# Hybrid block on eight cores: attention stacks of bfloat16 parts laid out by on-chip DMAs instead of selection matmuls

## The chip, the cores and the metric

The kernel runs on all eight cores of one Trainium2 chip. Each core takes two of the 16 sequences and never talks to the others. The time is the device time in microseconds of the slowest core; lower is better.

## The reference, cut to what matters

```python
x = x + attn_a(layernorm(x))    # gated linear attention, a scan over T = 256 tokens
x = x + ffn(layernorm(x))       # linear + 8 low-rank experts, the top 2 by softmax
x = x + attn_b(layernorm(x))
x = x + ffn(layernorm(x))       # the same weights again

def attn_b(x):                  # H = 16 heads of D = 8
    q, k = apply_rope(heads(x @ Wq.T + bq)), apply_rope(heads(x @ Wk.T + bk))
    v = heads(x @ Wv.T + bv)
    attn = softmax(einsum('bthd,bshd->bhts', q, k) / sqrt(D))
    return einsum('bhts,bshd->bthd', attn, v) @ Wo.T + bo
```

x is 16 x 256 x 128 in float32. The change touches `attn_b`.

## The kernel before, in words

A core works on two sequences, called streams 0 and 1 (the number behind the point in the names below). Each step of the network is a named step of one engine, and `ORDER` is a table written out for each engine: SyncE, GpSimd, ScalarE, TensorE and VectorE each run their steps in exactly that order, and wait on semaphores inside a step. So an order decides what stands behind a wait. `WARM` says how many fill matmuls on zeros TensorE runs ahead of a step, for stream 0 and stream 1.

Steps `ln1_*` to `x1` are the layer norm and the first attention (seven levels, `scale*`, `keep*`, `lev*`, with gates multiplied up by `tot*`), `ln2_*` and `f1_*` to `x2` the first feed-forward, `ln3_*` to `x3` the second attention, `ln4_*` and `f2_*` to `x4` the second feed-forward.

In the second attention queries and keys are projected (`bq bqs bk bks`), rotated by VectorE (`rope_*`), summed (`rot_*`) and split into three bfloat16 parts that together hold the float32 value: `hi` is the rounded sum, `mid` the rounded remainder, `lo` the rest of it (`hi_*`, `rest_*`, `mid_*`, `lo_*`). The query side of these runs on GpSimd and ScalarE, the key side on VectorE and ScalarE. A product of float32 precision is then the sum of six products of parts. For one matmul to form all six, queries and keys are laid out in stacks: 16 groups of eight rows on the 128 partitions, one group for a dimension of one of two heads, with slots 0 to 5 holding the parts named in `Q_SLOTS` and `K_SLOTS`; slots 6 and 7 are 0 in the queries' stack and 1 in the keys' (the `spare` column), and slot 6 of some groups is later overwritten with the negated row maxima of the scores. A stack is 128 partitions x 8 pairs of heads x 256 tokens, one for queries and one for keys, for each stream.

Before, a stack is built in four steps of two pairs (`stack0` to `stack3`). TensorE (L800) multiplies a 0/1 matrix `select` (loaded at the start, 1,536 KB) with each of the three parts and sums in PSUM: 12 matmuls of 128x256 a step, queries into one bank and keys into another. ScalarE (L509) takes each bank out as bfloat16, 128x512, two evacuations a step. The banks are used again by the next step, so TensorE waits for ScalarE from step to step. In all 96 matmuls and 16 evacuations.

Then for each head TensorE forms the scores (`max0` to `max15`, L824, two banks in turn) and VectorE reads their row maxima (L1181). `shift0` to `shift2` bring the maxima of a group of heads into the queries' stack: GpSimd splits them (L405 to L408), TensorE turns them (L847), ScalarE takes them out (L519), SyncE issues a small DMA (L318). Stream 0's groups are heads 0 to 3, 4 to 7 and 8 to 15; stream 1's are 0 to 7, 8 to 11 and 12 to 15. Only then can `score` of those heads run (L870): the matmul gives scores less their maximum, ScalarE takes the exponential (L528, three banks in turn), four heads at a time go through `av` (L889, 16 matmuls), `take` (L538), and eight at a time through `strips` (L903) and `norm`. `oT`, `wo` and `x3` end the attention of a stream. The maxima of stream 1 stand among the scores of stream 0 in TensorE's order. `clear` is a memset of `p_o` that the first `av` needs.

## Time and profile before

| | |
|---|---|
| device time, median of 3 runs | 106.33 us (105.61 to 106.48) |
| profiled execution, span of its slowest core | 104.2 us |
| spans of the eight cores | 101.5 to 104.2 us |
| TensorE busy | 84.5 us |
| VectorE busy | 65.4 us |
| ScalarE busy | 53.9 us |
| GpSimd busy | 23.7 us |

The profile is of one execution. Its page gives the span from the first to the last instruction of the slowest core and no total of its own; the device times of the runs lie some 1.4 to 2.3 us above that span. In the rows further down, PE is TensorE (PEld its weight loads), DVE VectorE, ACT ScalarE, POOL GpSimd, SP SyncE, and L with a number is a line of the kernel. `<-` in square brackets names what ended the idle time ahead of an instruction. A busy time of TensorE counts pipelined matmuls that overlap.

### The profile page before, as it was taken

Reading aid. Unit: us, or ns where it says so; the run is one execution under the profiler, and the core shown is the slowest. Engines: PE = TensorE matmul, PEld = TensorE weight load, DVE = VectorE, ACT = ScalarE, POOL = GpSimd, SP = SyncE. Lnnn points to the kernel's source line nnn. Section 1 sums busy time; section 2 is a strip of 40 time slices with the busy share of each in tenths; the row PEclk is TensorE's granted clock in tenths of the full one; section 3 lists DMA queues with packets and bytes.
Section 4 is the critical chain, followed back from the end, with each engine's and each line's share of the span. In section 5 each row is a group of like instructions: output and inputs, shape, how many; then the busy total and the mean of one; then the engine's idle time right before and its main releaser. Section 6 shows DMA issues by size and latency. Waiting matters only on the chain.

```text
span 104.2 us, 2048 instructions; the slowest of 8 cores (101.5 to 104.2 us)
## 1 busy us (share of the span) xinstructions
PE 84.5 (81%) x735; PEld 57.5 (55%) x735; DVE 65.4 (63%) x201; ACT 53.9 (52%) x127; POOL 23.7 (23%) x59
## 2 busy tenths in 40 slices
...
DMA packets 1906, 4.01 MB, mean 38 GB/s; under 512 B 168, under 2 KB 1384, under 8 KB 1640
## 3 DMA queue, kind: packets, MB, share of 16 engines
...
q14 instruction: 4, 0.03, 0.1%
...
## 4 chain that ended last, share of the span: by engine, by line
PE 48%; DVE 18%; POOL 6%; issue 6%; ACT 6%; POOLq 1%; DVEq 0%
PE gen L800 8%; PE p_o L889 6%; PE p_max L824 5%; DVE neg_max L1181 5%; ACT prob L528 3%; PE p_o L800 3%; DVE ln_xn L961 3%; POOL ln_rstd L342 3%; POOL tot L374 2%; PE p_score L556 2%; PE p_max L596 2%; PE p_turn L903 2%; DVE x L972 2%; PE p_turn L847 2%; PE p_score L870 1%
## 5 line engine op out<-in xcount | busy, mean ns | idle before, releaser
L1181 DVE TENSOR_REDUCE neg_max<-p_max 128x2 f32<-128x512 f32 x32 | 20.7, 685 | 7.7 <-PE p_max L824 7.6
L528 ACT ACTIVATE prob<-p_score 128x512 f32<-128x512 f32 x22 | 12.1, 594 | 0.0
L824 PE MATMUL p_max<-k_stack,q_stack 64*128 64x256 bf16 x64 | 9.8, 273 | 1.3 <-DVE neg_max L1181 1.1
L342 POOL TENSOR_TENSOR ln_rstd<-ln_v,minus_half 128x2 f32<-128x2 f32 x8 | 6.2, 775 | 20.1 <-DVE ln_v L950 20.0
L889 PE MATMUL p_o<-prob,v_ones 128*9 128x256 f32 x128 | 8.4, 379 | 2.1 <-ACT prob L528 1.9
L469 ACT ACTIVATE gated<-gated 128x256 f32<-128x256 f32 x14 | 5.9, 422 | 4.2 <-DVE gated L1031 2.9
L447 ACT ACTIVATE ln_xn<-ln_xc,ln_rstd 128x128 f32<-128x128 f32 x8 | 3.2, 399 | 8.8 <-POOL ln_rstd L342 8.6
L509 ACT ACTIVATE q_stack<-gen 128x512 bf16<-128x512 f32 x8 | 4.8, 596 | 5.6 <-PE gen L800 5.4
L870 PE MATMUL p_score<-q_stack,k_stack 64*128 64x256 bf16 x44 | 6.8, 272 | 0.5 <-ACT prob L528 0.5
L556 PE MATMUL p_score<-zeros 128*128 128x256 bf16 x46 | 6.8, 273 | 0.0
L405 POOL CAST neg_hi<-neg_max 128x8 bf16<-128x8 f32 (+1 forms) x6 | 1.4, 227 | 23.4 <-DVE neg_max L1181 23.4
L824 PEld LDWEIGHTS p_max<-k_stack,q_stack 64*128 64x128 bf16 x64 | 3.4, 94 | 6.0 <-issue 2.9
L1190 DVE RECIPROCAL rsum<-p_turn 128x16 f32<-128x16 f32 x4 | 1.0, 255 | 8.8 <-PE p_turn L903 8.8
L528 ACT ACTIVATE prob<-gen 128x512 f32<-128x512 f32 x10 | 6.0, 596 | 0.7 <-PE p_score L870 0.6
L556 PE MATMUL gen<-zeros 128*128 128x256 bf16 x31 | 5.3, 336 | 1.1 <-DVE zeros L930 1.1
L889 PEld LDWEIGHTS p_o<-prob,v_ones 128*9 128x9 f32 x128 | 3.0, 89 | 5.6 <-issue 4.0
L538 ACT ACTIVATE o_strip<-p_o 128x256 f32<-128x256 f32 x8 | 3.0, 381 | 4.8 <-PE p_o L889 4.8
L1031 DVE TENSOR_TENSOR gated<-gated,tot 128x256 f32<-128x256 f32 x12 | 5.2, 433 | 0.2
L556 PEld LDWEIGHTS gen<-zeros 128*128 128x128 bf16 x31 | 3.7, 123 | 2.0 <-DVE zeros L930 1.1
L556 PEld LDWEIGHTS p_score<-zeros 128*128 128x128 bf16 x46 | 4.4, 98 | 0.6 <-DVE att_small L1044 0.2
L800 PE MATMUL gen<-rot_q_lo,select 128*128 128x256 bf16 x16 | 4.5, 282 | 0.0
L800 PE MATMUL gen<-rot_q_mid,select 128*128 128x256 bf16 x16 | 4.5, 282 | 0.0
...
## 6 DMA issues: line engine op xcount, KB each, us to landing
select<-in_select SPq DMA_DIRECT2D x1, 1536.0 KB, 13.1
...
x_in<-in_x SPq DMA_DIRECT2D x2, 128.0 KB, 4.9
values<-in_values ACTq DMA_DIRECT2D x1, 256.0 KB, 5.3
out<-x SPq DMA_DIRECT2D x2, 128.0 KB, 2.0
masks<-in_masks SPq DMA_DIRECT2D x1, 128.0 KB, 6.3
q_stack<-shift_rows SPq DMA_DIRECT2D x4, 4.0 KB
```

Of the source, the lines that this page charges most:

```text
L342: pool.tensor_tensor(m["rstd"][:, :], m["v"][:, :], minus_half[:, :], ALU.pow).then_inc(s["rstd_done"].sem, 1)
L447: act.activation(m["xn"][:, 1, :], m["xc"][:, :], ACT.Copy, scale=m["rstd"][:, 1:2]).then_inc(s["xn1_done"].sem, 1)
L469: act.activation(pieces(gated[c][:, n + 1], m, False), pieces(gated[c][:, n], m, False), ACT.Copy).then_inc(carried.of(c), 1)
L509: act.activation(dst[at.c][:, pairs, :], stack_bank[at.c][n][:, 0, :].rearrange("p (i t) -> p i t", i=STACKED), ACT.Identity, bias=bias).t ...
L528: act.activation(prob[:, n % BATCH, :, :], p_score[head % 3][:, 0, :].rearrange("p (a t) -> p a t", a=2), ACT.Exp, scale=float(HD) ** -0.5 ...
L556: pe.matmul(to[:, 0:WARM_COLUMNS], zeros[:, 0:P], zeros[:, 0:WARM_COLUMNS], start=True, stop=True)
L800: mm = pe.matmul(stack_bank[c][n][:, 0, pair * T:(pair + 1) * T], select[:, n, i, STACKED * u + pair, :], rot[t][part][c][:, :], start=i = ...
L824: mm = pe.matmul(p_max[use % 2][:, 0, a * T:(a + 1) * T], q_stack[c][rows, p, a * P:(a + 1) * P], k_stack[c][rows, p, :], start=True, stop ...
L870: mm = pe.matmul(p_score[head % 3][:, 0, s * T:(s + 1) * T], k_stack[c][rows, p, s * P:(s + 1) * P], q_stack[c][rows, p, :], start=True, s ...
L889: mm = pe.matmul(p_o[row:row + HD + 1, 0, 0:T], v_ones[at.c][:, s, head, :], prob[:, head % BATCH, s, :], start=s == 0, stop=s == TILES - 1)
L1031: dve.tensor_tensor(pieces(gated[c][:, n + 1], m, True), pieces(gated[c][:, n], m, True), gate, ALU.mult).then_inc(scaled.of(c), 1)
L1181: dve.tensor_reduce(neg_max[:, at.c, :, half, n // 2], p_max[use % 2][:, 0, :].rearrange("p (a s) -> p a s", a=TILES), X, ALU.max, negate= ...
```

## The change

The stacks are no longer built by matmuls. For each stream and each of the six slots one DMA copies a part of the queries and a part of the keys from their rows into the slot of all 16 groups: 128 KB in pieces of 512 bytes, SBUF to SBUF, from all 128 partitions to the 16 partitions `slot::8`. That is twelve transfers, all issued by SyncE; each waits for its two parts and for the fill. To allow one transfer for both sides the parts lie in one tile and the two stacks in another. Slots 6 and 7 are filled once at the start: two memsets a stream over the whole stacks (0 for queries, two bfloat16 ones in a 32-bit word for keys), on VectorE for stream 0 and on GpSimd for stream 1. `select`, its load and its wait go, with `stack0` to `stack3` on TensorE and ScalarE. The maxima of a stream wait for all six placements (`placed`). All five orders and the numbers of fill matmuls are new.

```diff
+PLACES = dict(enumerate(zip(Q_SLOTS, K_SLOTS)))
+PLACED = 16 * len(PLACES)
-    "sync": """x_load.0 x_load.1 shift0.0 shift1.0 shift2.0 shift0.1 shift1.1 shift2.1 store.0 store.1""",
+    "sync": """x_load.0 x_load.1 place0.0 place1.0 place3.0 place4.0 place2.0 place5.0 place0.1 shift0.0 place1.1 place3.1 place4.1
+place2.1 place5.1 shift1.0 shift2.0 shift0.1 shift1.1 shift2.1 store.0 store.1""",
-    "gpsimd": """ln1_rstd.0 ln1_rstd.1 xb.0 tot1.0 xb.1 tot2.0
...
+    "gpsimd": """fill.1 ln1_rstd.0 ln1_rstd.1 tot1.0 tot2.0
...
-    "scalar": """ln1_norm.0 ln1_xT.0 vo_out.0 ln1_norm.1 q_out.0 tg.0 tk.0 scale1.0
...
-score2.1 score3.1 shift1.1 score4.1 score5.1 score6.1 take0.1 score7.1 ln4_norm.0 score8.1 score9.1 take1.1 shift2.1
-ln4_xT.0 score10.1 score11.1 take2.1 score12.1 score13.1 score14.1 score15.1 f2_exp.0 take3.1
+    "scalar": """ln1_norm.0 ln1_xT.0 vo_out.0 tk.0 tg.0 q_out.0 ln1_norm.1 scale1.0
...
+scale64.1 att.1 f1_ghT_out.0 ln2_norm.1 ln2_xT.1 ln3_norm.0 f1_exp.1 ln3_xT.0 f1_ghT_out.1 hi_q.0 hi_k.0 mid_q.0 mid_k.0
+ln3_norm.1 ln3_xT.1 hi_q.1 hi_k.1 mid_q.1 shift0.0 mid_k.1 score0.0 shift1.0 score1.0
...
+score7.1 take0.1 score8.1 score9.1 ln4_norm.0 shift2.1 take1.1 ln4_xT.0 score10.1 score11.1 score12.1 score13.1
+score14.1 take2.1 score15.1 f2_exp.0 take3.1
-    "tensor": """ln1_T.0 vo.0 q.0 zg.0 zk.0 v.0
...
-f1_out.0 ln2_T.1 f1_routed.1 ln3_T.0 bq.0 bqs.0 bk.0 f1_base.1 f1_ghT.1 bks.0 f1_out.1 bv.0 ln3_T.1 stack0.0 bq.1 bqs.1 bk.1
-bks.1 stack1.0 max0.0 bv.1 max1.0 stack2.0 max2.0 max3.0 stack3.0 max4.0 max5.0 stack0.1 max6.0 shift0.0 max7.0 stack1.1
-max8.0 max9.0 stack2.1 max10.0 shift1.0 max11.0 stack3.1 max12.0 score0.0 max13.0 score1.0 score2.0 max14.0 score3.0 max15.0
+    "tensor": """vo.0 ln1_T.0 zg.0 zk.0 v.0 q.0
...
+f1_base.0 f1_out.0 ln2_T.1 f1_routed.1 ln3_T.0 bq.0 bks.0 bqs.0 bk.0 f1_ghT.1 f1_base.1 f1_out.1 bv.0 ln3_T.1 bq.1 bqs.1
+bk.1 bks.1 max0.0 max1.0 bv.1 max2.0 max3.0 max4.0 max5.0 max6.0 max7.0 shift0.0 max8.0 max9.0 shift1.0 max10.0 max11.0
+score0.0 score1.0 score2.0 max12.0 max13.0 score3.0 max14.0 max15.0 score4.0 score5.0 score6.0 max0.1 av0.0 max1.1
+max2.1 score7.0 shift2.0 max3.1 av1.0
...
+strips1.1 oT.1 wo.1 ln4_T.1 f2_routed.1 f2_ghT.0 f2_base.0 f2_base.1 f2_out.0 f2_ghT.1 f2_out.1""",
...
+rope_q.0 rope_k.0 rot_k.0 x2.1 rest_k.0 ln3_stats.1 ln3_norm.1 lo_k.0 clear.0 bv_out.0 rope_q.1 rope_k.1 max0.0 max1.0
+rot_k.1 max2.0 max3.0 max4.0 max5.0 max6.0 max7.0 rest_k.1 max8.0 max9.0 bv_out.1 lo_k.1 max10.0 max11.0 max12.0 max13.0
...
-    "start": (20, 0), "ln1_T": (8, 2), "lev0": (1, 0), "ln2_T": (14, 3), "lev4": (0, 2), "lev128": (0, 5), "f1_out": (4,
-    1), "f1_routed": (0, 6), "ln3_T": (2, 5), "oT": (0, 1), "wo": (0, 6), "ln4_T": (0, 1), "f2_routed": (0, 6), "f2_ghT":
-    (0, 15), "f2_out": (0, 1), "lev2": (0, 4), "lev32": (0, 1), "lev16": (0, 1),
+    "start": (18, 0), "ln1_T": (0, 1), "q": (0, 4), "lev2": (0, 9), "lev8": (1, 0), "lev128": (1, 1), "y": (0, 3),
+    "ln2_T": (6, 5), "f1_routed": (0, 5), "f1_ghT": (2, 0), "f1_out": (0, 4), "ln3_T": (4, 20), "bq": (1, 1), "bk": (3,
+    0), "bv": (1, 6), "oT": (0, 6), "wo": (0, 1), "ln4_T": (0, 10), "f2_routed": (0, 5), "f2_ghT": (0, 1),
...
+        def fill(engine):
+            def step(at):
+                engine.memset(q_stack[at.c].bitcast(F32), 0.0).then_inc(filled[at.c].sem, 1)
+                engine.memset(k_stack[at.c].bitcast(F32), TWO_ONES).then_inc(filled[at.c].sem, 1)
+            return step
+
+        def place(engine, slot):
+            q_part, k_part = (PARTS.index(part) for part in PLACES[slot])
+            def step(at):
+                both = parts[at.c]
+                engine.wait_ge(filled[at.c].sem, 2)
+                for t, part in zip("qk", PLACES[slot]):
+                    done = {"hi": hi_done, "mid": mid_done, "lo": lo_done}[part]
+                    engine.wait_ge(done[t].sem, at(done[t]))
+                source = bass.AP(tensor=both, offset=q_part * T,
+                                 ap=[[2 * len(PARTS) * T, P], [(len(PARTS) + k_part - q_part) * T, 2], [1, T]])
+                engine.dma_start(stack[at.c][slot::SLOTS, :, :, :], source).then_inc(placed[at.c].sem, 16)
+            return step
...
-                    sp.dma_start(select_bits[:, :], dram["select"]).then_inc(select_loaded.sem, 16)
...
-            for u in range(STACKS):
-                steps[f"stack{u}"] = stack_taken(u)
+            for slot in PLACES:
+                steps[f"place{slot}"] = place(act, slot)
...
+                        pe.wait_ge(placed[c].sem, PLACED)
-                    if n % (2 * STACKED) == 0:
-                        pe.wait_ge(stack_out.sem, at(stack_out, n // STACKED + 2))
...
-                        pe.wait_ge(stack_out.sem, STREAMS * 2 * STACKS)
+                        pe.wait_ge(rot_c["k"].sem, STREAMS)
```

## Rows read from the trace of the kernel before

**Rows 1.** The page: span, and the chain that ended last, by line
```profile
span 104.2 us, 2048 instructions; the slowest of 8 cores (101.5 to 104.2 us)
...
PE gen L800 8%; PE p_o L889 6%; PE p_max L824 5%; DVE neg_max L1181 5%; ACT prob L528 3%; PE p_o L800 3%; DVE ln_xn L961 3%; POOL ln_rstd L342 3%; POOL tot L374 2%; PE p_score L556 2%; PE p_max L596 2%; PE p_turn L903 2%; DVE x L972 2%; PE p_turn L847 2%; PE p_score L870 1%
```

**Rows 2.** Busy time by stretch; columns: stretch, engines busy, TensorE clock, DMA share, GB/s
```profile
47.20:60.00 12.80, 12.80 (x107) 8.39 (x108) 9.35 (x17) 9.51 (x20) 3.30 (x9) 1.00 0.01 3
60.00:87.70 27.70, 22.91 (x248) 10.92 (x244) 15.72 (x34) 21.54 (x47) 3.63 (x14) 1.00 0.01 2
41.20:45.00 3.80, 3.80 (x18) 2.98 (x16) 0.68 (x2) 1.67 (x3) 0.00 (x0) 0.55 0.00 0
95.20:97.40 2.20, 2.20 (x21) 1.94 (x20) 0.30 (x3) 0.81 (x3) 0.00 (x0) 1.00 0.20 60
```

**Rows 3.** Timeline of VectorE; start us, us, engine, line, what [idle before <- releaser]
```profile
4.17 0.48 DVE L943 BATCH_NORM_STATS2 ln_stats<-x_in 128x6 f32<-128x128 f32 x2 [3.17 <-DMA x_in<-in_x]
...
11.93 0.73 DVE L1031 TENSOR_TENSOR gated<-gated,g 128x256 f32<-128x256 f32 x1
...
40.99 0.41 DVE L1152 TENSOR_TENSOR rot_k_lo<-rot_k_rest,rot_k_mid 128x256 bf16<-128x256 f32 x1
...
47.61 0.69 DVE L1181 TENSOR_REDUCE neg_max<-p_max 128x2 f32<-128x512 f32 x1 [1.15 <-PE p_max L824]
...
53.72 0.27 DVE L1162 MEMSET p_o<- 128x256 f32 x1
...
60.31 3.14 DVE L1181 TENSOR_REDUCE neg_max<-p_max 128x2 f32<-128x512 f32 x5 [1.04 <-PE p_max L824]
```

**Rows 4.** Timeline of ScalarE
```profile
9.45 0.40 ACT L447 ACTIVATE ln_xn<-ln_xc,ln_rstd 128x128 f32<-128x128 f32 x1 [1.65 <-POOL ln_rstd L342]
...
37.59 0.42 ACT L436 ACTIVATE rot_k_hi<-rot_k_r 128x256 bf16<-128x256 f32 x1
...
60.57 1.08 ACT L528 ACTIVATE prob<-p_score 128x512 f32<-128x512 f32 x2
...
66.83 0.38 ACT L538 ACTIVATE o_strip<-p_o 128x256 f32<-128x256 f32 x1 [1.25 <-PE p_o L889]
67.35 0.60 ACT L528 ACTIVATE prob<-gen 128x512 f32<-128x512 f32 x1
...
85.29 0.38 ACT L538 ACTIVATE o_strip<-p_o 128x256 f32<-128x256 f32 x1 [1.25 <-PE p_o L889]
...
86.56 1.09 ACT L528 ACTIVATE prob<-p_score 128x512 f32<-128x512 f32 x2
```

**Rows 5.** The chain that ended last, in order of time: start us, us, what
```profile
46.59 0.66 PE p_o L800 x6
```

**Rows 6.** Timeline of TensorE around stream 1's projections
```profile
40.79 0.44 PE L596 MATMUL p_score<-early,ln_xn 128*128 128x128 f32 x2 [2.37 <-DVE ln_xn L961]
...
43.22 1.06 PE L613 MATMUL p_score<-ln_xT,late 128*128 128x256 f32 x2
...
47.18 0.39 PE L824 MATMUL p_max<-k_stack,q_stack 64*128 64x256 bf16 x2
```

**Rows 7.** The page: DMA issues, KB each, us from issue to landing
```profile
select<-in_select SPq DMA_DIRECT2D x1, 1536.0 KB, 13.1
...
values<-in_values ACTq DMA_DIRECT2D x1, 256.0 KB, 5.3
out<-x SPq DMA_DIRECT2D x2, 128.0 KB, 2.0
```

**Rows 8.** Timeline of SyncE, its DMA issues
```profile
0.74 0.96 SPq L302 DMA_DIRECT2D x_in<-in_x  x2
```

**Rows 9.** The line that issues the shift transfers; ns min/median/max
```profile
L318 SPq DMA_DIRECT2D q_stack<-shift_rows x6: 520/523/678, 56.8 to 82.8; - x6
```

**Rows 10.** Timeline of GpSimd
```profile
5.29 0.69 POOL L342 TENSOR_TENSOR ln_rstd<-ln_v,minus_half 128x2 f32<-128x2 f32 x1 [4.31 <-DVE ln_v L950]
...
39.98 0.67 POOL L392 TENSOR_TENSOR rot_q_lo<-rot_q_rest,rot_q_mid 128x256 bf16<-128x256 f32 x1
```

More of the change, by code:

```diff
@@ L75 @@
-score0.1 max10.1 strips1.0 score1.1 score2.1 max11.1 oT.0 score3.1 max12.1 score4.1 wo.0 shift1.1 score5.1 max13.1 score6.1
-max14.1 av0.1 score7.1 max15.1 score8.1 score9.1 av1.1 shift2.1 ln4_T.0 score10.1 score11.1 f2_routed.0 av2.1 score12.1
-score13.1 score14.1 score15.1 strips0.1 av3.1 strips1.1 oT.1 wo.1 f2_ghT.0 f2_base.0 f2_out.0 ln4_T.1 f2_routed.1 f2_ghT.1
-f2_base.1 f2_out.1""",
-    "vector": """ln1_stats.0 ln1_norm.0 ln1_stats.1 ln1_norm.1 g.0 k.0 qm.0 scale1.0 diag.0 keep1.0 scale2.0 v_out.0 scale4.0 keep2.0
@@ L80 @@
-scale8.0 k.1 g.1 scale16.0 keep4.0 qm.1 scale32.0 keep8.0 scale64.0 att.0 diag.1 scale1.1 v_out.1 x1.0 ln2_stats.0 scale2.1
-scale4.1 ln2_norm.0 keep1.1 scale8.1 keep2.1 keep4.1 scale16.1 f1_max.0 scale32.1 keep8.1 f1_rank.0 scale64.1 att.1
-f1_weigh.0 f1_gh.0 x1.1 ln2_stats.1 x2.0 ln2_norm.1 ln3_stats.0 f1_max.1 ln3_norm.0 f1_rank.1 f1_weigh.1 f1_gh.1 rope_q.0
-rope_k.0 rot_k.0 x2.1 ln3_stats.1 rest_k.0 ln3_norm.1 bv_out.0 lo_k.0 rope_q.1 rope_k.1 max0.0 rot_k.1 max1.0 rest_k.1
-max2.0 max3.0 lo_k.1 max4.0 bv_out.1 max5.0 clear.0 max6.0 max7.0 max8.0 max9.0 max10.0 max11.0 max12.0 max13.0 max14.0
@@ new lines @@
+ln3_norm.1 ln3_xT.1 hi_q.1 hi_k.1 mid_q.1 shift0.0 mid_k.1 score0.0 shift1.0 score1.0 score2.0 score3.0 score4.0
+score5.0 score6.0 take0.0 score7.0 shift2.0 take1.0 score8.0 score9.0 score10.0 score11.0 score12.0 score13.0 score14.0
+take2.0 shift0.1 score15.0 take3.0 score0.1 score1.1 score2.1 score3.1 oT_out.0 score4.1 shift1.1 score5.1 score6.1
+score7.1 take0.1 score8.1 score9.1 ln4_norm.0 shift2.1 take1.1 ln4_xT.0 score10.1 score11.1 score12.1 score13.1
+score14.1 take2.1 score15.1 f2_exp.0 take3.1 oT_out.1 ln4_norm.1 ln4_xT.1 f2_exp.1 f2_ghT_out.0 f2_ghT_out.1""",
+    "tensor": """vo.0 ln1_T.0 zg.0 zk.0 v.0 q.0 ln1_T.1 lev0.0 lev1.0 zg.1 zk.1 lev2.0 q.1 lev4.0 v.1 lev8.0 lev0.1 lev16.0 lev32.0
```

99 lines of the change are left out of this document (34 added, 65 removed).

## The prediction

> **What bounds the kernel now.** I read the page first, then the chain of waits, then the busy time by stretch, and last the timelines of VectorE and ScalarE. No engine is full over the whole span, TensorE the nearest with 84.5 us (table of times), so stretches have to be read one by one. The chain's shares by line show where the end is set: building the stacks (L800, into `gen` and `p_o`) holds 8% and 3% of 104.2 us, some 12 us, more than any other line [rows 1]; one piece of it is the six matmuls at 46.59 us, 0.66 us [rows 5]. The stretches say why. From 47.2 to 60.0 us TensorE is busy for 12.8 of 12.8 us, VectorE for 9.4 and ScalarE for 9.5: TensorE alone sets the pace, and the reader sees it in the maxima, which wait for `p_max` (1.04 us before the five at 60.31) [rows 2, 3]. From 60.0 to 87.7 us ScalarE is the fullest, 21.5 of 27.7 us, and its gaps are waits for the values matmuls ahead of a `take` (1.25 us at 66.83 and at 85.29) [rows 2, 4]. The first maximum is read at 47.61 us, the first exponential runs at 60.57 us, the ninth at 67.35 us, the last pair at 86.56 us [rows 3, 4]. Behind the last one lies stream 1's tail, some 16 us to the end of the span.
>
> **The change, part by part.**
>
> *The head.* Today ScalarE has `ln1_norm.1` ahead of `q_out.0`, and waits for stream 1's rows until 9.45 us; then come three evacuations, and `scale1.0` starts on VectorE at 11.93 us [rows 3, 4]. The new order has `tk.0 tg.0 q_out.0` ahead of it. Against that, `vo.0` now stands before `ln1_T.0`, and `values` lands 5.3 us after its issue at about 1.2 us [rows 7], so the transpose comes some 0.6 us later. I replay this as `scale1.0` 1.1 us earlier. From there to 38 us the levels and the first feed-forward are chains over VectorE whose items are the same in a new order; I carry 0.7 us of the 1.1 and keep -1.5 to +0.6 us as bounds. The fills: one VectorE memset of 256 columns took 0.27 us [rows 3], two of 1,024 are at most 2.2 us, inside the 3.17 us for which VectorE waits for `x_in` [rows 3]: nothing. GpSimd's two have no row. At its rate for a two-input operation of 256 columns (0.67 us [rows 10]) they would be 5.4 us and hold up the root at 5.29 us by 1.1 us; at VectorE's rate they end inside its 4.31 us of idle time [rows 10]. I take nothing, since a memset reads nothing, and keep 1.1 in the range. The `select` load that goes (1,536 KB [rows 7]) was last in its queue and its data were used only at 41 us: nothing.
>
> *Placing stream 0.* Of the pieces, `lo_k.0` comes last, at 41.4 us, and `lo_q.0` at 40.65 [rows 3, 10]; less 0.7 that is 40.7. Four of the six transfers are issued by then. The kind of issue: two loads of `x_in`, 128 KB in 512-byte pieces like these, took 0.96 us of SyncE [rows 8], and a shift's SBUF-to-SBUF issue 0.52 us [rows 9]. I take 0.52. The sixth is issued at 41.2. Landing: a store of 128 KB landed 2.0 us after its issue [rows 7]; a store goes to HBM, so I take it as the upper side of a quiet transfer. Landed: 43.2 us. Meanwhile TensorE has no stack between `ln3_T.1` (40.79) and `bq.1` (43.22) [rows 6]: with the four projections at 0.43 us each it is done at 42.7, so the placement comes last. Matmul to read was 0.43 us (47.18 to 47.61 [rows 3, 6]): the first maximum is read at 43.65 instead of 47.61 us, 4.0 us earlier, head included. Bounds of a placement: below, the 0.44 us of all 16 DMA engines that the store's bytes took (0.20 of 2.2 us [rows 2]), which 0.52 of issue hides; above, 1.09 us (the `select` load, 13.1 us for twelve times 128 KB [rows 7]).
>
> *The stretch of maxima.* The five maxima at 60.31 took 3.14 us [rows 3], 0.62 us each with nothing between. The first score comes after `max11.0`, which needs the bank that `max9.0` frees: ten reads are 6.2 us, `rot_k.1` and `rest_k.1` between them 0.8 us (0.41 each [rows 3]), so 50.65 us; with the two matmul pairs and a hand-over the first exponential is at 51.2 instead of 60.57 us. 9.4 us are gained here: the 4.0, and 5.4 because 96 stack matmuls and 16 evacuations (0.6 us and more each) no longer stand among the maxima. Six matmuls of 256 columns were 0.66 us [rows 5], a head's pair 0.22: at its own pace a maximum needs 0.22 us of TensorE in 0.62, so it is VectorE that bounds this stretch then.
>
> *What is late next.* SyncE works in order: `place1.1 place3.1 place4.1 place2.1 place5.1` stand ahead of `shift1.0`. `place2.1` waits for `lo_k.1`, which VectorE runs after `max9.0` and `bv_out.1`: 51.45 us. Two placements later, at 52.5, the shift is issued and lands at 54.5 (2.0 us as for the store). `score4.0` waits for it, and with it the exponentials, which were through with the fourth at 53.2: a new wait of about 1.7 us. `shift2.0` then needs `max15.0` (six more reads, 55.2 us), GpSimd, TensorE behind `av0.0` and again 2.0 us: the ninth exponential is at 60.1 instead of 67.35 us. The head start has shrunk from 9.4 to 7.3 us. Stream 1's placements land by 54.0, ahead of `max0.1` at 55: hidden.
>
> *From the ninth exponential on.* 24 exponentials and six takes follow, 20.3 us to the last now [rows 4]. TensorE is at 22.9 of 27.7 us with few stack matmuls in it, VectorE at 15.7 [rows 2], and what orders the exponentials stays. One gap goes: `take2.1` now stands behind `score14.1`, so the 1.25 us at 85.29 [rows 4] is covered; I count 0.4 of it, as the next wait is near. The tail behind keeps its chain (values, strips, projection, norm, routing, output); `x4.0` and stream 0's output matmuls move into its gaps. Nothing, with 0.3 either way.
>
> *The clock.* Before `ln3_T.1` TensorE was idle for 2.37 us [rows 6], and then its granted clock was 0.55 between 41.2 and 45.0 us [rows 2], nearer the 1.2 than the 2.4 GHz level. Now 20 fill matmuls stand there; I used 0.43 us a projection for it, against 1.06 for the first now [rows 6]. If the fills don't hold the clock, the projections end 1.7 us later, 1.2 us behind the placement.
>
> *Sum.* 7.3 + 0.4 = 7.7 us: the span goes from 104.2 to 96.5 us. The page gives the profiled execution's span and no total; the median of the runs, 106.33, lies 2.1 us above it. 106.33 - 7.7 = 98.6 us.
>
> *A rule of the Trainium skill.* The store writes from 128 partitions and needed 0.44 us of the DMA engines [rows 2]; a placement writes to every eighth partition. "SBUF — State Buffer", section "Door 1: the DMA port swizzle", says that the partition number picks one of 16 ports and that a transfer is only as wide as the ports it reaches: 16 partitions eight apart reach eight. By that page's 435 GB/s a placement would be an estimated 0.60 us, and the sum 7.3 us. No row here shows it; the rival that goes by it is priced below from rows.
>
> **The rivals.** With d for one placement's time on its slowest stage, stream 0 is ready at 38.8 + 6d (its first issue waits for `hi_k.0`, 38.0 less 0.7 [rows 4]), which is 6d - 4.4 later than above, and `shift1.0` lands 5d - 2.65 later: together 11d - 7.05 us.
> (a) *Placements at half the store's rate.* d = 0.88: 2.6 us are lost, gain 5.1, time 101.2. For: the writes go to 16 partitions only. Against: 0.44 is the only quiet rate shown. This is what the rule above would make of it at the store's rate.
> (b) *Slower than before: the queue of placements.* The gain is gone at 11d - 7.05 = 7.7, d = 1.34 us. With d = 1.6 the kernel is 2.8 us slower, 109.2. It is one mechanism: SyncE or the DMA rings pass 256 short pieces slowly, and first `max0.0`, then `shift1.0` stand behind them. For: the loads at the start took 1.09 us per 128 KB. Against: those came from HBM to eight cores at once and still were under 1.34.
> (c) *The clock falls among the maxima.* TensorE streams 0.22 us in each 0.62 from 43.6 to 50.6, less than in any stretch of the table [rows 2]. At the lower level each pair of matmuls takes 0.2 us more, a hand-over from one to the next loses about 0.1 in each of ten, and after it 3.8 us (as 41.2 to 45.0) of scores and values run at half speed: 1.0 + 1.9 = 2.9 us, gain 4.8, time 101.5. "TensorE: Matmul & The Clock Gate", section "A second HAM failure mode: psum-queue depth-cycling", describes such a fall through many short waits between groups. For: a 2.37 us gap did it here. Against: the gaps now are 0.4 us each.
> (d) *The gain is handed back.* Scores of stream 0 now meet maxima of stream 1 with the same TensorE order to serve both; a score that is late behind a maximum or an `av` delays four exponentials and their `take`. Two more waits of 1.25 us, as the two now [rows 4], are 2.5 us: gain 5.2, time 101.1. For: such waits are there already. Against: TensorE has some 8 us less to do.
>
> **How the numbers follow.** The forecast 0.47, its own range 97.3 to 100.0 (head and tail). (d) 0.17, (c) 0.14, (a) 0.13. (b) 0.06, and 0.03 for d near 1.3, where nothing changes. About 1% (1.06 us) is what a measurement here can tell. Faster by more: 0.47 + 0.17 + 0.14 + 0.13 = 0.91, less 0.01 for mishaps; same 0.04, slower 0.06. The range is 96.8 to 102.8: below, the head's other bound; above, (a), (c) and (d) and a part of two of them together.
>
> **What would show it.** Right: placements 0.5 us apart on SyncE, landing within 2.0; first maximum near 43.7, reads 0.62 us apart; first exponential near 51.2; a wait of 1 to 2 us ahead of `score4.0` ended by the shift's transfer; ninth exponential near 60. Wrong: a clock below 1 between 43 and 55 us, first maximum after 45, the ninth exponential to the last over 21 us, or `scale1.0` later than 11.9.

## The result, and the profile after it

The kernel got slower where 98.6 us were forecast: 107.7 us (106.94 to 108.36, 4 runs) against 106.24 us on the same chip, ratio 1.0149, 95% interval 1.0105 to 1.0193: 1.5% slower, clear of the noise though under 2%. Ratios compare executions in the fast state alone; in a second, slower state one die's cores show a lower clock or the time is over 1.5% above the fastest, and the profiles of e3 and e12 below are of such executions. The page of its slowest core, its spans, and the placements:

```profile
span 105.2 us, 1877 instructions; the slowest of 8 cores (100.5 to 105.2 us)
...
PEclk9985589999759999999995555999999999997555
...
DVE neg_max L1169 6%; DMA values<-in_values 6%; ACT prob L545 5%; SPq L313 4%; DMA stack<-shift_rows 4%; POOL ln_rstd L369 3%; POOL tot L401 3%; PE p_o L876 3%; PE p_max L630 3%; PE gen L777 2%; PE gen L756 2%; DVE ln_xn L949 2%; PE p_max L
...
stack<-parts SPq DMA_DIRECT2D x12, 128.0 KB, 2.4
...
values<-in_values ACTq DMA_DIRECT2D x1, 256.0 KB, 6.2
```

```profile
core 0: 101.7 us, clock 0.933
...
core 5: 105.2 us, clock 0.859
...
core 7: 100.5 us, clock 0.915
```

The stack matmuls (L800 of before, 11% of the chain [rows 1]) are gone. In their place the chain holds the `values` load, 6% of 105.2 us, the queue of placements (L313) and a shift's landing. The cores now lie 4.7 us apart, and the slowest sets the time. Windows of core 5 (columns as in [rows 2]) show where its clock was near the 1.2 GHz level:

```profile
42.20:48.60 6.40, 5.02 (x36) 3.71 (x36) 4.88 (x16) 1.57 (x4) 2.94 (x5) 1.00 0.48 123
...
50.50:54.20 3.70, 2.40 (x14) 0.64 (x12) 3.70 (x8) 1.10 (x3) 1.15 (x4) 1.00 0.14 35
55.20:57.00 1.80, 1.80 (x12) 0.74 (x10) 1.80 (x5) 0.23 (x1) 0.00 (x0) 0.50 0.31 77
...
57.00:61.90 4.90, 2.66 (x11) 0.81 (x10) 3.19 (x6) 2.17 (x5) 0.57 (x3) 0.50 0.45 112
...
96.00:103.00 7.00, 5.50 (x23) 4.34 (x22) 3.37 (x14) 1.08 (x4) 0.00 (x0) 0.50 0.06 19
```

One core's page can mislead when cores differ, so all kernels are compared by the start of the same instructions, read from each core's timeline; the table has the median of the eight cores (us; "exp" is an exponential of a head, "tail" the time from the start of the last one to the end of the span, lowest and highest core).

| kernel | first product of a level | rotation of stream 0 | first maximum | exp 1 | exp 5 | exp 9 | exp 32 | tail |
|---|---|---|---|---|---|---|---|---|
| before | 11.6 | 35.2 | 47.2 | 60.2 | 62.1 | 67.0 | 86.7 | 17.0-17.1 |
| after | 13.1 | 38.6 | 48.3 | 56.1 | 60.9 | 67.6 | 85.1 | 17.4-18.9 |
| e1 start back | 11.4 | 35.8 | 45.5 | 53.4 | 59.6 | 66.3 | 83.8 | 17.4-18.3 |
| e2 head of before | 11.3 | 35.2 | 45.0 | 52.8 | 58.9 | 65.6 | 83.2 | 17.4-19.1 |
| e9 `vo` first, in before | 14.3 | 37.5 | 48.9 | 61.8 | 63.7 | 68.6 | 88.3 | 17.0-17.1 |
| e7 two on ScalarE | 11.8 | 35.6 | 45.5 | 53.3 | 57.1 | 64.1 | 81.5 | 17.4-19.1 |
| e10 and tail of before | 11.7 | 35.6 | 45.4 | 53.4 | 57.3 | 64.6 | 82.2 | 17.0-17.1 |
| e11 and fills ahead | 11.7 | 35.6 | 45.4 | 53.6 | 57.3 | 63.7 | 81.1 | 17.0-17.1 |
| e12 and rows first | 11.9 | 35.7 | 45.6 | 53.8 | 57.2 | 63.8 | 81.4 | 17.0-17.1 |

Read from left to right: after is 3.4 us late at the rotation. From there to the last exponential it needs 46.5 us where before needed 51.5, so the change does bring 5.0 us; 1.6 us of that are left at the last exponential (86.7 to 85.1). The tail takes back 0.4 us on most cores and up to 1.9. The profiled execution of after was its fastest (106.94 us). e3 and e4 below have the same steps and fills as after up to the rotation, and there it comes at 40.1 and 40.0 us: the loss of the head varies by 1.5 us from one execution to the next.

**The head.** TensorE's timeline at the start, core 5:

```profile
7.54 0.76 PE L591 MATMUL p_turn<-values 128*128 128x128 f32 x2 [3.00 <-DMA values<-in_values]
...
9.63 1.22 PE L630 MATMUL p_o<-ln_xT,early 128*128 128x256 f32 x2 [0.47 <-ACT ln_xT L463]
10.65 1.06 PE L630 MATMUL p_max<-ln_xT,early 128*128 128x256 f32 x2
```

`values` lands here 6.2 us after its issue (5.3 in [rows 7]; 4.9 to 6.2 over the cores of before, 4.6 to 6.7 over those of after). TensorE, whose 18 fills were over at 4.55, stands idle for 3.00 us, and what follows runs at the lower level: a projection takes 1.22 and 1.06 us. The wait is 1.2 to 3.0 us by core, and the projections behind it are at that pace on seven of eight. On core 7 alone, after a wait of 1.43 us, they are not, and its first product is at 11.3 us; on core 2, after 1.24 us, it is at 12.7, on the others up to 14.7.

**The middle.** SyncE and TensorE, and the exponentials on ScalarE, core 5:

```profile
L313 SPq DMA_DIRECT2D stack<-parts x12: 551/551/1804, 42.3 to 57.7; - x12
...
DMA to landing us min/median/max: 2.3/2.4/4.0
```

```profile
55.08 4.45 SPq L313 DMA_DIRECT2D stack<-parts  x5
59.58 7.72 SPq L341 DMA_DIRECT2D stack<-shift_rows  x2
```

```profile
48.57 0.40 PE L811 MATMUL p_max<-stack 64*128 64x256 bf16 x4 [0.53 <-DVE rot_k_s L1122]
...
61.97 0.39 PE L857 MATMUL p_score<-stack 64*128 64x256 bf16 x1 [2.31 <-DMA stack<-shift_rows]
...
63.36 1.89 PE L876 MATMUL p_o<-prob,v_ones 128*9 128x256 f32 x16
...
65.76 0.39 PE L834 MATMUL p_turn<-early,shift_cols 128*16 128x128 f32 x2
```

```profile
60.87 0.22 POOL L435 TENSOR_TENSOR shift_cols<-neg_max,neg_hi 128x16 f32<-128x16 f32 x1
```

```profile
62.62 0.60 ACT L545 ACTIVATE prob<-p_score 128x512 f32<-128x512 f32 x1 [3.29 <-PE gen L857]
...
68.88 0.60 ACT L545 ACTIVATE prob<-gen 128x512 f32<-128x512 f32 x1 [0.66 <-PE p_score L857]
```

Five placements of stream 1 hold SyncE for 4.45 us, the last of them for 1.80 instead of 0.55; `shift1.0` is issued at 59.58, and the exponentials stand for 3.29 us. Then the third shift's columns are ready on GpSimd at 61.1, but TensorE turns them at 65.76 only: it first does what stands ahead of them, the scores that `shift1.0` had held up, three maxima and `av0.0`, which at the lower level takes 1.89 us. The ninth exponential, 6.3 us after the fifth, follows from that. Over the cores the granted clock falls to 0.50 at 51.4 to 55.7 us, among the maxima of stream 0, after a run of matmul pairs with a wait for a bank between one and the next, and it stays there until 63.7 to 66.3.

### The profile page after: what moved, and what is told of

Read it like the earlier page. It is cut to its first block, busy times and chain, and to the rows that moved or that the text cites. A ratio compares the mean times of both kernels' runs of the same rounds, so it can differ in the third digit from the quotient of the medians.

```text
span 105.2 us, 1877 instructions; the slowest of 8 cores (100.5 to 105.2 us)
## 1 busy us (share of the span) xinstructions
PE 82.3 (78%) x649; PEld 53.9 (51%) x649; DVE 67.2 (64%) x203; ACT 43.9 (42%) x111; POOL 25.5 (24%) x61
## 4 chain that ended last, share of the span: by engine, by line
PE 35%; issue 17%; DVE 15%; DMA 10%; ACT 9%; POOL 7%; SPq 4%; ACTq 0%; POOLq 0%; DVEq 0%
DVE neg_max L1169 6%; DMA values<-in_values 6%; ACT prob L545 5%; SPq L313 4%; DMA stack<-shift_rows 4%; POOL ln_rstd L369 3%; POOL tot L401 3%; PE p_o L876 3%; PE p_max L630 3%; PE gen L777 2%; PE gen L756 2%; DVE ln_xn L949 2%; PE p_max L811 2%; PE p_score L573 2%; PE p_score L857 2%
## 5 line engine op out<-in xcount | busy, mean ns | idle before, releaser
L811 PE MATMUL p_max<-stack 64*128 64x256 bf16 x64 | 11.6, 303 | 2.3 <-DVE neg_max L1169 1.8
L573 PE MATMUL p_score<-zeros 128*128 128x256 bf16 x67 | 10.0, 282 | 0.0
L857 PE MATMUL p_score<-stack 64*128 64x256 bf16 x44 | 7.7, 305 | 2.6 <-DMA stack<-shift_rows 2.6
L811 PEld LDWEIGHTS p_max<-stack 64*128 64x128 bf16 x64 | 3.8, 99 | 9.2 <-DVE neg_max L1169 6.8
L573 PEld LDWEIGHTS p_score<-zeros 128*128 128x128 bf16 x67 | 6.7, 102 | 1.0 <-issue 0.2
L857 PEld LDWEIGHTS p_score<-stack 64*128 64x128 bf16 x44 | 2.9, 101 | 5.3 <-DMA stack<-shift_rows 3.7
L857 PE MATMUL gen<-stack 64*128 64x256 bf16 x20 | 4.3, 300 | 0.5 <-DMA stack<-shift_rows 0.4
L949 DVE TENSOR_SCALAR ln_xn<-x,ln_mv,ln_rstd 128x128 f32<-128x128 f32 x6 | 3.4, 559 | 2.0 <-POOL ln_rstd L369 1.9
L613 PE MATMUL p_max<-early,ln_xn 128*128 128x128 f32 x6 | 1.3, 300 | 4.0 <-DVE ln_xn L949 4.0
L756 PE MATMUL gen<-late,ln_xT 128*128 128x128 f32 x14 | 3.6, 349 | 0.6 <-ACT f_ghT L463 0.6
```

Of the source, the lines that this page charges most:

```text
L573: pe.matmul(to[:, 0:WARM_COLUMNS], zeros[:, 0:P], zeros[:, 0:WARM_COLUMNS], start=True, stop=True)
L756: pe.matmul(ffn_sum[t][at.c][j], tile(ln[tag][at.c]["xT"], j), const["wT"], start=True, stop=False)
L811: mm = pe.matmul(p_max[use % 2][:, 0, a * T:(a + 1) * T], q_stack[c][rows, p, a * P:(a + 1) * P], k_stack[c][rows, p, :], start=True, stop ...
L857: mm = pe.matmul(p_score[head % 3][:, 0, s * T:(s + 1) * T], k_stack[c][rows, p, s * P:(s + 1) * P], q_stack[c][rows, p, :], start=True, s ...
L949: dve.tensor_scalar(m["xn"][:, 0, :], src[:, 0, :], m["mv"][:, 0, 0:1], m["rstd"][:, 0:1], ALU.subtract, ALU.mult).then_inc(s["xn_done"].s ...
```

## The experiments

Medians of the runs; each ratio is to the kernel before on the same chip, with its 95% interval. All from e1 to e8 and from e10 to e12 are edits of after, some of them on top of others, and e9 is one of before. Where two runs were made on different chips or at different times, their ratios compare better than their medians.

**The head: e1, e2, e5, e6, e9.** In e1 `vo.0` goes back behind `ln1_T.0`, with the fills of the start:

```
-    "tensor": """vo.0 ln1_T.0 zg.0 ...
+    "tensor": """ln1_T.0 vo.0 zg.0 ...
-    "start": (18, 0), "ln1_T": (0, 1),
+    "start": (20, 0), "ln1_T": (8, 1),
```

> The changed kernel with three things of the start put back: the transpose ln1_T.0 ahead of vo.0, 20 fill matmuls at the start and 8 ahead of ln1_T.0. Theory H1 (vo.0 waits for the values load, TensorE stands idle and its clock falls right there): scale1.0 starts near 11 us on every core instead of 11.3 to 14.7, the first rotation of stream 0 about 1.5 us earlier than 38.7 (median of cores), no granted clock near 0.5 between 9 and 14 us; time about 106.2 us. Rival H2 (the new order of the levels, and the clock between 24 and 29 us, cost more than the start): the rotation moves by under 0.7 us, time 107.2 or more.

104.17 us, ratio 0.9826 (0.9783 to 0.9869). TensorE at the start, core 5:

```profile
7.18 0.44 PE L616 MATMUL gen<-early,ln_xn 128*128 128x128 f32 x2 [0.15 <-DVE ln_xn L952]
7.52 0.49 PE L594 MATMUL p_turn<-values 128*128 128x128 f32 x2
...
8.10 0.70 PE L633 MATMUL p_o<-ln_xT,early 128*128 128x256 f32 x2
```

The fills last until the rows come, nothing waits for `values`, and a projection takes 0.70 us again. The rotation is 2.9 us earlier than after's, where 1.5 was expected, and the time 2.0 us below what was expected. In e2 every step from `ln1` to `x2` stands in before's order on all four engines, with before's fills there:

```
-    "tensor": """vo.0 ln1_T.0 zg.0 zk.0 v.0 q.0 ln1_T.1 ...
+    "tensor": """ln1_T.0 vo.0 q.0 zg.0 zk.0 v.0 ln1_T.1 ...
...
-    "start": (18, 0), "ln1_T": (0, 1), "q": (0, 4), "lev2": (0, 9), ...
+    "start": (20, 0), "ln1_T": (8, 2), "lev0": (1, 0), "lev2": (0, 4), ...
```

> The changed kernel, but every step of the first attention and the first feed-forward in the order of before on all engines, with the fill matmuls of before for them; from ln3 on all as changed. Theory H (3.5 us of the loss come from the head, the placements gain some 2 to 3): the first rotation of stream 0 is at 35.2 us on the median core, as before, against 38.7 changed; everything behind keeps its distance; time about 104.0 us, faster than before by 2%. Rival: the head is slower because of the fills of the stacks or the loads, not the orders: rotation at 37 us or later, time 106.5 or more. Rival D: the second attention itself loses: time 106 with the rotation at 35.2.

104.42 us, 0.9861 (0.9824 to 0.9898). The rotation is at 35.2 us, as theory H had it, but the time is 1.4% under before and not 2%, and no better than e1's: the rest of the head's new order makes no difference that the times can tell. e5 takes back the fills alone, e6 the order alone:

```
e5:  -    "start": (18, 0), "ln1_T": (0, 1),    +    "start": (20, 0), "ln1_T": (8, 1),
e6:  -    "tensor": """vo.0 ln1_T.0 ...         +    "tensor": """ln1_T.0 vo.0 ...
```

> The changed kernel with 20 fill matmuls at the start and 8 ahead of ln1_T.0 again (18 and none in the change), vo.0 still ahead of ln1_T.0. Theory H1a (the wait of vo.0 for the values load is what costs; the 8 fills stand behind that wait and can't bridge it): scale1.0 stays near 13 us on the median core, the 8 fills add 0.9 us before the transpose, time 107.5 to 108.5 us. Rival H1b (it is the fills that keep the clock): scale1.0 near 11.5, time about 104.5 us.

> The changed kernel with only ln1_T.0 ahead of vo.0 again, its own fills (18, none). Theory H1a: the early transpose and projections need not wait for values, scale1.0 near 11.4 us as with both put back, time about 104.5 us. Theory H1b (the fills): the clock is low from 5 to 12 us, since TensorE does nothing between the fills and the transpose; scale1.0 near 12.5, time about 106 us.

e5: 107.88 us, 1.0149 (1.0109 to 1.0188), the rotation at 38.4 us. e6: 107.15 us, 1.0104 (1.0047 to 1.0162), at 37.0 us. So neither edit alone gives e1's 104 us, and in e6 theory H1a's 104.5 missed: `vo.0` in front costs what it does whatever the fills, and `ln1_T.0` in front with no fills ahead of it wins 1.6 of the 3.4 us: its own wait for the first rows then lets the clock fall on some cores (first product at 10.9 to 13.6 us by core, after waits of 1.5 to 2.6 us). Last, e9 puts this part alone into the kernel before:

```
-    "tensor": """ln1_T.0 vo.0 q.0 ...
+    "tensor": """vo.0 ln1_T.0 q.0 ...
-    "start": (20, 0), "ln1_T": (8, 2),
+    "start": (18, 0), "ln1_T": (0, 2),
```

> The kernel before with one part of the change alone: vo.0 stands ahead of ln1_T.0 on TensorE, 18 fills at the start and none ahead of ln1_T.0; everything else, the selection matmuls too, as before. Theory H (the wait for the values load ahead of TensorE's first transposes, with the clock that falls in it, is the whole loss of the head): the first level's first product (11.63 us, median of the cores before) at 12.5 to 13.5 us with cores far apart, stream 0's rotation (35.23) at 37 to 39 us, time 2 to 3% over before, 108 to 109 us. Rival O (the loss of the head comes from the new order of the levels and of the first feed-forward behind it, which this kernel has not): under 1 us at the rotation, time within 1%.

108.43 us, 1.025 (1.0211 to 1.029). TensorE on core 7, the slowest:

```profile
8.26 0.77 PE L574 MATMUL p_turn<-values 128*128 128x128 f32 x2 [3.18 <-DMA values<-in_values]
...
10.36 1.22 PE L613 MATMUL p_max<-ln_xT,early 128*128 128x256 f32 x2 [0.47 <-ACT ln_xT L436]
```

Similar rows and a like loss: first product at 14.3 us, rotation 2.2 us late, end 2.5% late. Theory H holds for that much of the head. The other 1.2 us of the 3.4 lie between `x1.0` and the rotation. e9 needs 16.1 us there on every core, as before, and e2 16.5 on every core; the kernels with the new order of that stretch need 15.8 on the cores whose clock holds and up to 18.3 on the others, six of eight in after and four in e1. So that order with its fills is 0.7 us quicker than e2's where the clock holds and up to 1.8 slower where it doesn't; what in it lets the clock fall was not tried by itself.

**The clock among the maxima: e3, e11.** e3 puts two fills ahead of each maximum's matmuls of stream 0, behind its wait for the bank:

```
+    "max": (2, 0),
```

> The changed kernel with two more fill matmuls (0.22 us) ahead of each maximum of stream 0, nothing else. Theory C (the clock at 0.5 from about 55 to 66 us costs 1 to 2 us, since scores and values run at half speed and the first maxima of stream 1 wait): granted clock 1.0 over that stretch, the ninth exponential 1 to 1.5 us earlier relative to the first, time about 106.6 us. Rival: SyncE's queue of placements sets this stretch whatever the clock: the ninth exponential moves by under 0.4 us, time 107.5 to 107.9; the extra matmuls may even hold up the maxima.

107.68 us, from runs too far apart for a ratio (105.25 to 108.88). The lowest of them is under after's lowest, 106.94, so a gain is neither shown nor excluded. Its timeline (VectorE) and windows, core 0:

```profile
51.92 1.34 DVE L1172 TENSOR_REDUCE neg_max<-p_max 128x2 f32<-128x512 f32 x2 [0.72 <-PE p_max L814]
53.42 1.34 DVE L1172 TENSOR_REDUCE neg_max<-p_max 128x2 f32<-128x512 f32 x2 [0.16 <-PE p_max L814]
54.92 1.34 DVE L1172 TENSOR_REDUCE neg_max<-p_max 128x2 f32<-128x512 f32 x2 [0.16 <-PE p_max L814]
```

```profile
50.00:55.00 5.00, 4.72 (x34) 2.27 (x32) 3.96 (x8) 0.72 (x2) 1.22 (x4) 1.00 0.11 26
55.00:60.00 5.00, 4.71 (x36) 1.81 (x34) 4.79 (x10) 2.03 (x6) 0.67 (x3) 1.00 0.18 42
```

The clock holds there (on two cores it falls from 62.4 or 62.8 us on), and from the fifth to the ninth exponential it is 5.6 us instead of 6.7; but the maxima come 0.75 us apart (1.50 from pair to pair) instead of 0.62 (3.68 for six in after), since the fills stand between the bank's release and the maximum. The ninth exponential is 29.0 us behind the rotation, as in after. e11 (on e10, below) has the fills ahead of that wait, into a bank that is free there:

```
+                    if c == 0 and 2 <= n < 12:
+                        if n == 2:
+                            pe.wait_ge(rot_c["k"].sem, 1)
+                        warm("max", at, gen[0][:, 0, :])
                     if use >= 2:
                         pe.wait_ge(max_read.sem, use - 1)
-                    warm("max", at, p_max[use % 2][:, 0, :])
```

> As e10_tail_back, and two fill matmuls of 256 columns ahead of the wait for the bank (not behind it, as in e3_fill_maxima) of each of the maxima 2 to 11 of stream 0, into a bank that nobody reads there. Theory C (the clock among the maxima is worth about 1.1 us between the fifth and the ninth exponential, and e3 lost it because its fills stood in the chain from one maximum to the next): clock 1.0 from 45 to 65 us, maxima still 0.66 us apart, the ninth exponential 1 us earlier than in e10, time about 1 us below e10's, 101 us. Rival Q (TensorE's queue is what the maxima wait for): maxima 0.75 us and more apart, time as e10 or above it.

101.32 us, 0.9575 (0.9539 to 0.9611), against 101.76 for e10. Core 6, windows of e10 and of e11:

```profile
50.00:55.00 5.00, 4.43 (x25) 1.74 (x24) 4.90 (x10) 1.85 (x5) 0.66 (x3) 0.67 0.41 100
55.00:60.00 5.00, 4.91 (x34) 1.44 (x32) 2.31 (x4) 3.33 (x7) 0.57 (x3) 0.50 0.15 38
```

```profile
50.00:55.00 5.00, 4.71 (x36) 1.90 (x35) 5.00 (x11) 1.14 (x3) 0.90 (x5) 1.00 0.22 52
55.00:60.00 5.00, 3.73 (x30) 1.57 (x34) 3.63 (x6) 3.61 (x8) 0.57 (x3) 0.84 0.42 107
```

The ninth exponential is 0.9 us earlier and the last 1.1, at the same rotation; what theory C said of the trace holds but for 55 to 65 us, where the clock still dips on seven cores. The two intervals overlap, so the 0.4 us between the medians may be noise. On the one core of e11 where the clock never fell between 50 and 65 us (3), and on two of e12 (4 and 5), the ninth exponential is 26.2 to 26.6 us behind the rotation, on all others of both 27.7 to 28.5: the dip that is left still costs 1.1 to 2.3 us there.

**The queue of placements and the shifts: e4, e7, e8, e12.** e4 issues `shift1.0` ahead of the last three placements of stream 1:

```
-place0.1 shift0.0 place1.1 place3.1 place4.1 place2.1 place5.1 shift1.0
+place0.1 shift0.0 place1.1 place3.1 shift1.0 place4.1 place2.1 place5.1
-... mid_k.1 score0.0 shift1.0 score1.0 ...     (ScalarE)
+... mid_k.1 shift1.0 score0.0 score1.0 ...
```

> The changed kernel with shift1.0 ahead of place4.1, place2.1 and place5.1 on SyncE and ahead of score0.0 on ScalarE, nothing else. Theory S (the wait of 2 to 3 us ahead of score4.0 is the shift's DMA behind five placements): the fifth exponential runs about 2.5 us earlier relative to the first (about 2.5 us behind it instead of 5), the ninth 0.5 to 1.5 us earlier, as stream 1's placements then come later for max0.1; time about 106.8. Rival: what is won there is lost again at max0.1, whose placements land later: the ninth exponential unchanged, time 107.5 to 107.9.

108.02 us, 1.0211 (1.0172 to 1.025); but its rotation came 1.3 us later than after's, ahead of anything that was edited, so it is judged by distances. First to fifth exponential 3.0 us instead of 4.8, and the fifth to the ninth 8.9 instead of 6.7. TensorE on core 2 says why: now the first maximum of stream 1 waits for its own placements, with `av0.0` and the third shift behind it. The wait moved, and from the rotation to the last exponential it is 46.9 us instead of 46.5.

```profile
62.63 0.61 PE L814 MATMUL p_max<-stack 64*128 64x256 bf16 x2 [2.39 <-DMA stack<-parts]
```

e7 (on e2) gives the last two placements to ScalarE's queue, behind its `shift1.0`:

```
-... place4.1 place2.1 place5.1 shift1.0 ...                       (SyncE)
+... place4.1 shift1.0 ...
-... score0.0 shift1.0 score1.0 ...                                (ScalarE)
+... score0.0 shift1.0 place2.1 place5.1 score1.0 ...
```

> As e2_head_before, but place2.1 and place5.1 are issued by ScalarE behind its shift1.0 instead of by SyncE. In e2 one of SyncE's five issues in a row took over 1 us on every core and shift1.0 stood behind it. Theory S (SyncE's queue is what the fifth exponential waits for): shift1.0 is issued some 2 us earlier, the fifth exponential runs 4 us or less behind the first instead of 6.1 us; the ninth 0.5 to 1.5 us earlier; time about 103.6 us. Rival S2 (the order on TensorE and the landing of stream 1's placements set the ninth): the ninth exponential within 0.4 us, time 104.1 to 104.7 us. If the long issue appears on ScalarE too, it comes with the traffic and not with SyncE.

103.07 us, 0.9686 (0.9617 to 0.9754): 1.3 us under e2, 1.9 by the ratios, with the fifth exponential and stream 1's first maximum both earlier. ScalarE on core 3 pays for it; its queue now has the long issue:

```profile
53.20 0.62 ACTq L316 DMA_DIRECT2D stack<-parts  x1
...
53.93 1.37 ACTq L316 DMA_DIRECT2D stack<-parts  x1
55.35 0.60 ACT L548 ACTIVATE prob<-p_score 128x512 f32<-128x512 f32 x1 [1.38 <-PE p_score L860]
```

e8 (on e2) turns the third shift's columns ahead of `max0.1` on TensorE, and copies its rows ahead of `take0.0`:

```
-... score4.0 score5.0 score6.0 max0.1 av0.0 max1.1 max2.1 score7.0 shift2.0 ...
+... score4.0 score5.0 score6.0 shift2.0 max0.1 av0.0 max1.1 max2.1 score7.0 ...
```

> As e2_head_before, but TensorE turns the third group of maxima (shift2.0) ahead of max0.1 and av0.0 instead of behind av0.0, max2.1 and score7.0, and ScalarE takes it out ahead of take0.0. Theory P (the ninth exponential waits for this shift, and the shift for TensorE's order: one av at half clock and four maxima): the ninth exponential runs about 2 us earlier than in e2 (65.6), the last about 1.5 us earlier, time about 103 us. Rival: something else, the maxima of stream 1 or the exponentials themselves, takes its place at once: the last exponential within 0.4 us of 83.2, time 104.1 to 104.7 us.

105.61 us, 0.9904 (0.9869 to 0.9938), no faster than e2 (the intervals overlap). Theory P missed: the ninth exponential came 1.5 us later, not earlier. The transposes ran at 59.21 us where e2 has them at 61.67 (core 2), but `av1.0` behind them ran at the lower level (1.90 us at 64.02, in e2 1.05 at 62.52), and `score8.0` stands behind it. On that core the lower level lasted until 68.2 us, in e2 until 61.6. On the two cores of e8 where it ended by 61.8 the ninth is 28.8 and 29.8 us behind the rotation, on the other six 30.2 to 32.5 (e2's median: 30.1), so the order was worth little by itself and the clock turned it into a loss. e12 (on e11) copies the second shift's rows ahead of `score0.0`:

```
-... mid_k.1 score0.0 shift1.0 place2.1 place5.1 score1.0 ...
+... mid_k.1 shift1.0 score0.0 place2.1 place5.1 score1.0 ...
```

> As e11_fill_ahead, and ScalarE runs shift1.0 (the copy of the second shift's rows) ahead of score0.0 and not behind it: in e11 the rows are ready on TensorE at 53.4 us, when ScalarE already waits 1.7 us for the first score. Theory S (the second shift's landing sets the fifth exponential, and through it the ninth and the end): the shift's issue 0.6 us earlier on SyncE (behind the third placement of stream 1, which is then what holds it), the fifth exponential at 56.7 and not 57.3 us, the last one 0.3 to 0.6 us earlier, near 80.6, time 100.8 us. Rival (the ninth exponential is set by the third shift, whose transposes stand behind four scores, three maxima and the first values on TensorE, however early the fifth exponential is): fifth exponential earlier as above, ninth and last unchanged, time 101.3 us.

100.98 us, 0.9471 (0.941 to 0.9532); by the ratios 1.0% under e11, on another chip, which its profile does not bear out. From the rotation the fifth exponential is 0.3 us earlier (21.8 to 21.5), the ninth is where it was (28.1 both) and the last too (45.6 both). By the trace the rival holds: the third shift, behind scores, maxima and `av0.0` on TensorE, sets the ninth, and how long that queue takes hangs on the clock (above). TensorE in e11 on core 6, with the columns ready at 58.6:

```profile
59.06 1.90 PE L882 MATMUL p_o<-prob,v_ones 128*9 128x256 f32 x16
...
61.85 0.39 PE L840 MATMUL p_turn<-early,shift_cols 128*16 128x128 f32 x2
```

**The tail: e10.** On e7, the last stretch in before's order on all engines (TensorE's is shown), with before's fills:

```
-strips1.1 oT.1 wo.1 ln4_T.1 f2_routed.1 f2_ghT.0 f2_base.0 f2_base.1 f2_out.0 f2_ghT.1 f2_out.1
+strips1.1 oT.1 wo.1 f2_ghT.0 f2_base.0 f2_out.0 ln4_T.1 f2_routed.1 f2_ghT.1 f2_base.1 f2_out.1
-    "oT": (0, 6), "wo": (0, 1), "ln4_T": (0, 10), "f2_routed": (0, 5), "f2_ghT": (0, 1),
+    "oT": (0, 1), "wo": (0, 6), "ln4_T": (0, 1), "f2_routed": (0, 6), "f2_ghT": (0, 15), "f2_out": (0, 1),
```

> As e7_two_on_scalar, and the last stretch as before: the order of the steps from stream 0's last feed-forward on and the fills at oT, wo, ln4_T, f2_routed, f2_ghT and f2_out. Theory T (the tail's fills, moved from f2_ghT.1 to ln4_T.1, let the clock fall on some cores, and the slowest core sets the time): last exponential to the end 16.9 to 17.1 us on all cores (17.4, and 18.3 to 19.1 on some, with the new tail), last exponential unchanged near 81.5, time 0.4 to 1.5 us below e7's, near 102.0 us. Rival: the tail's length comes from what arrives late on each core and not from its fills: still 17.4 and more, time as e7, 103 us.

101.76 us, 0.9614 (0.956 to 0.9669), 1.3 us under e7 by the medians and 0.8 by the ratios, whose intervals overlap. In the profiles the median core is the same (99.2 and 99.3 us) and the slowest ends at 99.8 instead of 101.7. The last exponential is even 0.8 us later, but the tail is 17.0 or 17.1 us on every core. Windows of the tail on the slowest core of each (2 of e7, 3 of e10; the last exponential is at 82.6 and 82.8 us):

```profile
93.00:99.50 6.50, 5.07 (x23) 4.01 (x22) 3.27 (x14) 1.08 (x4) 0.00 (x0) 0.60 0.07 20
```

```profile
93.00:99.50 6.50, 2.63 (x21) 1.89 (x18) 2.67 (x12) 0.43 (x2) 0.00 (x0) 1.00 0.07 20
```

The slow cores were those whose clock fell in it. Theory T holds for the tail's length; order and fills were put back together, and which of them does it is open.

## Why the prediction was wrong

The forecast was 7.7 us of gain; it is a loss of 1.5. By its own steps:

*The head* failed, and it has the sign of the result. It set the transposes 0.6 us later and all the same replayed `scale1.0` 1.1 us earlier, with 0.7 left at the rotation; neither of its bounds, -1.5 and +0.6, is near what came: `scale1.0` 1.4 us late and the rotation 3.4. Two things were missed. TensorE's wait for `values` is 1.2 to 3.0 us by core, for one landing time read from one core ([rows 7]) was taken for all; and its price is the wait and, more than that, the clock that falls in it, which doubles the projections behind. The forecast read the same pair in [rows 6] (idle 2.37 us, then 1.06 us a projection) and used it for the maxima and for `ln3_T.1` only. Shown by e1, e2 and e9 for 2.2 us; the other 1.2, between `x1.0` and the rotation, go with the new order and fills there (17.4 us in the median, 16.5 in e2, 16.1 before), and no run takes these apart.

*Placing stream 0* was right in kind: the 20 fills held the clock (1.00 over 42.2 to 48.6 us), and the placement does come last, as forecast. The row above names VectorE's `rot_k_s` (its end is 48.56 us on core 5), but the program has TensorE wait there for stream 0's rotation, over since 41.2, and for the sixth placement, which lands at 48.44. On all eight cores the matmul starts 0.14 us behind that landing; on core 1 it starts at 48.52 with `rot_k_s` ending at 48.53. The sizes were too small: the issue takes 0.55 us, but one follows another after 0.66, and a transfer lands in 2.3 to 2.5 us where 2.0 was the upper side. From the rotation the first maximum came at 9.7 us, where 9.0 was forecast (43.65 less 34.7).

*The stretch of maxima* held in its pace: 0.61 us a maximum, on VectorE of core 5,

```profile
50.53 3.68 DVE L1169 TENSOR_REDUCE neg_max<-p_max 128x2 f32<-128x512 f32 x6
```

for six. From the rotation the first exponential is at 17.5 us, 7.5 earlier than before, where 8.7 was forecast (9.4 less the 0.7 of the head).

*What is late next* named the right wait and not its size: the exponentials stand for 3.29 us on core 5 (1.8 to 3.3 by core) where 1.7 stood, because issues follow each other after 0.66 us and one of the five takes 0.76 to 1.80. The step behind it failed: the ninth exponential was forecast 4.9 us behind the end of stream 0's last maximum (60.1 less 55.2), and came 8.5 us behind it (median; 7.4 to 9.0 by core; 4.6 in before). The clock's fall of rival (c), at 0.14, came on every core, and with it the queue on TensorE in front of the third shift; but the maxima kept their pace, which (c) did not expect, and how much of the 3.6 us is the clock and how much the order is not shown. Of a head start of 7.5 us at the first exponential 2.8 are left at the ninth (29.0 us from the rotation instead of 31.7).

"TensorE: Matmul & The Clock Gate", section "A second HAM failure mode: psum-queue depth-cycling", of the Trainium skill describes a clock that falls through many short waits between groups of matmuls; the trace agrees, with a granted clock that goes from 1.00 to 0.50 among the maxima on core 5 (50.5 to 54.2, then 55.2 to 57 us) and one of 1.00 in e3's, where fills stand in the waits.

*From the ninth exponential on* was too low: 2.2 us are gained (19.7 to 17.5), not 0.4. The missing stack matmuls are not the reason, for the last of them ran at 59.7 us of before, ahead of the ninth. What shrank is ScalarE's waits: those over 0.2 us were eight here with 4.4 us in before (core 6), and are three with 2.1 us now (core 5):

```profile
74.90 0.38 ACT L555 ACTIVATE o_strip<-p_o 128x256 f32<-128x256 f32 x1 [1.25 <-PE p_o L876]
...
79.08 1.09 ACT L545 ACTIVATE prob<-p_score 128x512 f32<-128x512 f32 x2 [0.39 <-PE p_score L857]
...
84.52 0.60 ACT L545 ACTIVATE prob<-p_score 128x512 f32<-128x512 f32 x1 [0.49 <-PE gen L857]
```

The working counted one of the eight; the new order took five, and which of its steps did was not tried. It also called ScalarE the fullest engine from 60.0 to 87.7 us, where [rows 2] have TensorE at 22.9 and ScalarE at 21.5.

*The tail*, taken at nothing with 0.3 either way, costs 0.4 us, and up to 1.9 on the cores whose clock falls. Order and fills in it were new, and the working had no term for the fills. e10 shows this for the two together.

Rival (b) was no slower kernel by the queue: a placement passes every 0.66 us, not 1.34. Rival (a) was priced at 0.88: six placements took 0.48 of 6.4 us of the 16 DMA engines, 0.51 us each, nearer to the store's 0.44 than to twice that, and hidden by issues 0.66 apart. By the rule of the Trainium skill that was weighed ("SBUF — State Buffer", section "Door 1: the DMA port swizzle") the estimate was 0.60 us: the trace is under it by 0.09, and no run here separates a narrower write from the short pieces.

The sum, from the medians over the cores: +3.4 (head), -2.8 (rotation to ninth exponential), -2.2 (to the last), so -1.6 us at the last exponential; then +0.4 to +1.9 of tail on cores that now differ by 4.7 us. A median core ends 0.9 us earlier (102.8 for 103.7), the slowest 1.0 later (105.2 for 104.2). Placements with the head and the tail of before, two of them on another queue, and fills in the waits give 101 us: more than half of the forecast 7.7 us was there, 4.5 by the ratio of e11 and 5.6 by that of e12. By the ratios the head hid 3.1 us of it (after to e2) and the queue 1.9 (e2 to e7); the tail's 0.8 and the 0.4 of the fills lie within the intervals.
